# Extra TensorE products in the idle stretches of a quantized feed-forward tail

### What is the reference?

```python
def fp4_quant_dequant(x):
    xb = x.reshape(x.shape[:-1] + (x.shape[-1] // 16, 16))
    scale = jnp.maximum(jnp.max(jnp.abs(xb), axis=-1, keepdims=True) / 6.0, 1e-12)
    idx = jnp.searchsorted(_MID, jnp.abs(xb / scale))
    return (_GRID[idx] * jnp.sign(xb / scale) * scale).reshape(x.shape)

def fp4_linear(x, w):
    return jnp.einsum('bsk,nk->bsn', fp4_quant_dequant(x), fp4_quant_dequant(w))

gate, y = fp4_linear(x, w_gate), fp4_linear(x, w_up)     # 128 -> 352
out = x_before + fp4_linear(silu(gate) * y, w_down)      # 352 -> 128
```

### Which lines change?

40 products of an identity, in five places of the tail.

A helper multiplies the resident identity (bf16, 128 by 128) with 512 columns of the resident bf16 keys and writes the result to bank `R[0]`, where nothing reads it. It is called in five places of TensorE's program. All other instructions and their order are as before.

```diff
+            def keep_busy(products):
+
+                for _ in range(products):
+                    mm(R[0][:, :], ident_bf[:, :], k_bf[:, 0, 0:512], start=True, stop=True)
+
...
             o_transposes(B - 1, R[1][:, 0:2 * P])
+            keep_busy(8)
             rows_out(B + 1, R[1])
             quantized_to_T(0)
             rows_through(B + 1, R[1])
@@ -1847,7 +1853,9 @@
             gate_up(2)
             gate_up(3)
             pe.wait_ge(x4_moments, count(B - 1, 0, 5))
+            keep_busy(12)
             down(0)
+            keep_busy(4)
             quantized_to_T(1)
             pe.wait_ge(xqT_rdy, 2)
             gate_up(4)
```

### What did one profiled run look like?

How to read it: one execution, slowest core, us unless ns; L and a number is a source line. 1 busy time by engine, 2 the same in 40 slices (tenths; PEclk the granted TensorE clock), 3 DMA queues, 4 the chain that set the end, 5 groups by cost and what they waited for, 6 DMA issues and landing times.

```text
span 322.5 us, 5653 instructions
## 1 busy us (share of the span) xinstructions
PE 258.3 (80%) x1914; PEld 174.8 (54%) x1914; DVE 242.4 (75%) x613; ACT 128.3 (40%) x231; POOL 107.8 (33%) x84
## 2 busy tenths in 40 slices
PE   0469979987899999999779999765988863927945
PEld 0334434566788788888655555423655532515534
DVE  0677999755468778669979666897679878699792
ACT  0147868550514542453122244554456431411211
POOL 4214999994304315011242211252102221131110
PEclk9999999997899999999999999995799995885885
DMA  7900000000000000200000000000000000000001
GB/s 206 323 16 1 0 0 0 2 0 2 0 2 1 2 2 0 69 2 0 4 0 0 0 2 2 0 0 2 0 2 2 3 2 0 0 0 2 17 16 33
DMA packets 9682, 5.76 MB, mean 18 GB/s; under 512 B 2198, under 2 KB 9146, under 8 KB 9658
## 3 DMA queue, kind: packets, MB, share of 16 engines
q1 hardware_dynamic: 8576, 4.30, 5.1%
q10 hardware_dynamic: 1081, 1.14, 1.0%
HBM read 4.92 MB, written 0.52 MB: 17 GB/s over the span
## 4 chain that ended last, share of the span: by engine, by line
PE 58%; DVE 28%; issue 7%; ACT 3%; DMA 1%; POOL 1%; ACTq 1%; DVEq 0%
PE outs L1494 9%; DVE negmax L1134 4%; PE ring L1435 3%; PE scores L1477 3%; PE scores L1804 3%; PE scores L1393 3%; PE scores L1401 2%; PE outs L1414 2%; PE scores L1410 2%; PE scores L1395 2%; PE ring L1455 2%; PE scores L1610 2%; PE outs L1508 2%; DVE big L936 2%; DVE big L948 2%
## 5 line engine op out<-in xcount | busy, mean ns | idle before, releaser
L367 POOL TENSOR_TENSOR rn<-ssq,mhalf 128x24 f32 (+1 forms) x8 | 33.2, 4168 | 12.3 <-DVE ssq L841 12.2
L1494 PE MATMUL outs<-big,pe_room 128*128 128x96 f32 x256 | 35.5, 294 | 0.6 <-ACT pe_room L561 0.6
L1494 PEld LDWEIGHTS outs<-big,pe_room 128*128 128x128 f32 x256 | 32.8, 205 | 4.1 <-issue 2.1
L877 DVE TENSOR_REDUCE negmax<-ring 128x4 bf16<-128x1024 f32 x16 | 19.5, 1221 | 9.2 <-PE ring L1459 9.2
L371 POOL TENSOR_TENSOR qkn<-big,rn 128x1536 f32<-128x1536 f32 x8 | 22.1, 2762 | 9.3 <-PE ring L1435 9.1
L1134 DVE TENSOR_REDUCE negmax<-ring 128x4 bf16<-128x1024 f32 x16 | 19.5, 1220 | 3.7 <-PE ring L1688 3.6
L678 ACT ACTIVATE pe_room<-scores 128x1024 f32<-128x1024 f32 x16 | 15.5, 1021 | 16.1 <-PE scores L1711 16.1
L838 DVE COPY big<-scores 128x512 f32 (+1 forms) x24 | 16.4, 685 | 4.5 <-ACT pe_room L514 4.4
L428 POOL TENSOR_TENSOR rstd<-vpe,mhalf 128x4 f32<-128x4 f32 x8 | 8.1, 1010 | 28.7 <-DVE vpe L907 28.7
L1477 PEld LDWEIGHTS scores<-big 64*128 64x128 f32 x256 | 16.9, 189 | 0.4
L867 DVE CAST pe_room<-big 128x512 bf16<-128x512 f32 x16 | 10.0, 624 | 9.4 <-ACT big L549 7.4
(11 more groups left out here) (264 smaller groups left out, 651.9 us busy)
## 6 DMA issues: line engine op xcount, KB each, us to landing
c_rows<-in_ctx SPq DMA_DIRECT2D x1, 512.0 KB, 4.8
x_rows<-in_x SPq DMA_DIRECT2D x1, 512.0 KB, 6.1
qkn<-in_w SPq DMA_DIRECT2D x1, 512.0 KB, 8.1
wkv_s<-in_wkv SPq DMA_DIRECT2D x1, 512.0 KB, 9.1
out_rows<-x_rows SPq DMA_DIRECT2D x8, 64.0 KB, 1.5
cst<-in_consts ACTq DMA_DIRECT2D x1, 454.0 KB, 7.4
bc<-in_vecs ACTq DMA_DIRECT2D x1, 384.0 KB, 7.0
qkn<-in_qweights SPq DMA_DIRECT2D x1, 384.0 KB, 7.3
```

The lines of the kernel that those rows point to most:

```text
L367: nc.gpsimd.tensor_tensor(rn[:, t, :], ssq[:, t, :], mhalf[:, :], ALU.pow).then_inc(normed, 1)
L877: nc.vector.tensor_reduce(negmax0[par][:, :].rearrange("p (e k) -> p e k", e=2)[:, :, 2 * g:2 * g + 2], ring[:, :].rearrange("p (e k n) -> ...
L1494: last = mm(O[h // 4][:, (h % 4) * VN:(h % 4 + 1) * VN], probs[half][:, e * PAIRS + pair, :], v0[:, t, half, h * V0:h * V0 + VN], start=(h ...
```

### How long did it take before?

| | |
|---|---|
| time, median of 3 | 323.97 us (323.44 to 326.98) |
| the profiled execution's own time | 324.49 us |
| its span in the profile | 322.5 us |
| PE (TensorE) busy | 258.3 us, 80% |
| DVE (vector engine) busy | 242.4 us, 75% |
| ACT busy | 128.3 us, 40% |
| POOL (GpSimd) busy | 107.8 us, 33% |
| mean granted TensorE clock | 0.919 of full speed |

### What happened to the run time?

Faster: a run takes 0.81% less time than it did.

| | before | after |
|---|---|---|
| time, median of 20 | 323.76 us (322.95 to 327.64) | 322.97 us (319.99 to 325.24) |
| the profiled execution's own time | 324.49 us | 321.62 us |
| its span in the profile | 322.5 us | 319.8 us |
| PE busy | 258.3 us, 80% | 263.2 us, 82% |
| DVE busy | 242.4 us, 75% | 242.5 us, 76% |

The ratio is 0.9919, with a 95% interval of 0.9892 to 0.9947: about 323.76 x 0.0081 = 2.6 us faster. It leaves out the two executions after the change that took over 1.5% longer than the fastest (325.03 and 325.24 us); over all twenty and twenty, the ratio of the means is 0.9926 and that of the medians 0.9976. The times fall into groups some 2 us apart, so a median can jump where a mean moves little.

A forecast was written before the change was run, and what follows sets the result against it. The vector engine was taken to bound the tail, TensorE's clock counting where the vector engine waits for it. 323.97 - 2.0 - 0.4, with a little kept back, gave 321.8 us, 8 times in 10 between 319.3 and 324.4.

The forecast's parts named there:

- The last pair gives 2.0 us: Tail's end: last pair's transposes and products at the high clock, 4.47 - 2.45 = 2.0 us gained, most of it counted.
- Eight products fit into each idle stretch before the last two pairs and keep the clock up there: Before the last two pairs' transposes: eight products take 1.6 to 3.2 us against idle stretches of 3.00 and 2.51 us.
- The gate and up products of the tail's middle give a quarter of the 1.75 us: Gate and up products at 296.21, 5.02 us at the low clock: a quarter of the vector engine's wait counted, 0.4 us.
- the cap: Middle of the tail: the vector engine waits only 1.75 us for the gate and up products, which limits the gain there.
- The first eight and the twelve mostly bring nothing: The first two groups of added products stand in front of waits on the vector engine and mostly bring nothing.
- Products that come late could cost 0.7 us twice: At the low clock eight take 3.2 us, overrun the last 2.51 us wait by 0.7 us and another equally: 325.4 us.
- the middle's 0.4 us: The term counted for the gate and up products at 296.21, with only four added products in the idle stretch before.

### Why was the prediction right, and which of its steps missed?

The main cause of the 2.6 us is the clock under the last pair of down products. With only the eight products directly before that pair the ratio was 0.9929 (0.9898 to 0.9959). With only the eight before the third pair it was 1.0002 (0.9967 to 1.0038). In all four traces with products directly before the last pair, this pair took 2.78 or 2.79 us; in all four without them it took 4.46 us. In each of the first four the clock was already high when those products began, so they are shown to hold it and not to win it back. The forecast was 321.8 us in a range of 319.3 to 324.4; the measured ratio of 0.9919 (0.9892 to 0.9947) puts the time at 323.76 x 0.9919 = 321.1 us, and the median is 322.97 us.

- **The last pair gives 2.0 us.** The mechanism was right: its clock rose from 0.50 to 1.00, and from its last product to the end of the span 2.30 us passed before and 2.25 us after, so that the whole saving reaches the end. The size was a little too large: 4.46 - 2.78 = 1.68 us. The sum put 0.87 us of transposes (of the third pair) and 1.58 us of products (of the second) end to end, as if of one pair, and left out the 0.31 us in which TensorE waits for the scalar engine's copy between them. At the low clock that wait is hidden under the longer transposes.
- **Eight products fit into each idle stretch before the last two pairs and keep the clock up there.** Right that they fit: eight took 1.89 us, and TensorE still waited 1.28 and 1.64 us behind them. But a fast third pair by itself brought no gain: with only the eight before it, the vector engine set the start of the last pair, TensorE's wait grew from 2.51 to 3.38 us, and the clock fell in it.
- **The gate and up products of the tail's middle give a quarter of the 1.75 us that the vector engine waits for them.** In the traced execution after the change they gave 1.75 - 1.66 = 0.09 us: TensorE stood idle for 2.50 us behind the four products and the clock fell. In another execution, with the first 24 products alone, the same gate and up products took 2.63 us instead of 5.02 us and the vector engine's wait was gone, all of the cap. As an average the quarter can be neither confirmed nor refuted.
- **The first eight and the twelve mostly bring nothing.** For the twelve this held: from the first quantization of hidden rows to the second, where they stand, it took 294.12 - 279.92 = 14.20 us before and 293.24 - 279.04 = 14.20 us after, and 14.20 or 14.21 us in every other trace; what they do to the clock further on is not separated from the effect of the four behind them. For the eight it is open. From the tail's first quantization to the first of hidden rows it took 279.92 - 265.69 = 14.23 us before and 279.04 - 264.98 = 14.06 us after, only 0.17 us less. But with the first 24 products alone, two traced executions took 14.12 us and 12.86 us there, and in the second the first gate and up products took 2.63 us instead of 3.56 us. That second one was 2.94 us shorter than before from the tail's first quantization to the end: 1.37 us less at the start, 1.84 us less in the middle, and 0.27 us more behind it. Timed, these 24 alone gave a ratio of 0.9974 (0.9934 to 1.0013) over twelve executions. What they add on average is therefore not settled: the interval of the ratio puts the whole gain at 1.7 to 3.5 us, and the last pair takes 1.7 us of it.
- **Products that come late could cost 0.7 us twice.** No such loss shows in the traces. In the execution after the change the first eight ran about half at the low clock (0.50 up to 269.0 us, 1.00 from 269.5 us on) and still left TensorE 0.42 us of idle time before the next useful product, and those before the last pair left 1.64 us. With the first 24 alone, in one execution the first eight ran almost to their end at the low clock (0.50 up to 271.5 us), and the next useful product began 0.07 us later after the tail's first quantization than before the change. With twelve instead of four products behind the first down pair the next transposes began 0.69 us later than in an execution with four, but the vector engine was not waiting there.

So the sum came out near the measured gain in part by luck: the last pair was put 0.3 us too high, the middle's 0.4 us was nearly absent in the traced execution, and the start, put at nothing, gave 0.17 us there and 1.37 us in another execution.

One thing the forecast did not have at all: it took the clock's ups and downs from one trace as if they belonged to the program. They do so only in part: the last pair ran low in all four traces without products directly before it, but in the kernel before, the third pair's products took 2.47 us, since the clock fell under them, and in a kernel whose program is the same up to there they took 1.60 us. The Trainium skill, "TensorE: Matmul & The Clock Gate", section "Part 1: The HAM clock gate", says that the hardware's watch on TensorE runs freely and is not restarted by a kernel, so that one kernel gets its clock at different points in different runs. The 2.47 and 1.60 us agree with that. Of the groups of products, the eight before the last pair came with a fast last pair in four traces of four, and the first 24 alone with a fast middle in one of two.

### What carries over to other kernels?

Look for work of TensorE at the low clock on which nothing else overlaps and behind an idle stretch; products that need no new data and end before the wait does can hold a clock there that is still high. Here 8 of 40 products brought most of the gain, those directly before the last work. A faster TensorE in front of a wait that the vector engine ends brought nothing here, and since the clock fell at other points in other executions, one trace each is too few to judge such products by: compare lengths from a point that the change can't reach.

### What did the runs show of the hardware?

- The same instructions ran at either clock in different executions: without added products before it, the third pair's twelve products took 2.47 us in one kernel and 1.60 us in another; the middle's gate and up products took 5.03 us or 2.63 us with one and the same kernel, though on two chips.
- A product with an identity that nobody reads held the clock up: with eight of them (1.67 us for the seven recorded) in front of the last pair, the granted clock was 1.00 through to the end; without them it was 0.50 there.
- With TensorE idle for 3.38 us before the last pair, the clock was still 1.00 in the first part of that stretch (313 to 315 us) and 0.50 from 316 us on.
